# A graph network kernel: dense nodes of the last round around the gathered part of their own chunk, and scatter indices staged by VectorE

## The edit

In the last gather round a step now does `nodes_1` of chunk c, the gathered part of chunk c, and `nodes_2` of chunk c; in the last chunk both halves of the nodes come before the gathered part. ScalarE, TensorE and SyncE follow: SyncE loads a chunk of nodes one step ahead, ScalarE does its whole share of the network ahead of `spread` and of the root of the gathered layernorm. In the output stage the copy of the scatter indices moves from GpSimd to VectorE, and two waits of GpSimd ahead of it go. The other three rounds keep their order.

```diff
--- before.py
+++ after.py
@@ -231,6 +231,8 @@
         QE = 4
 
         def ln_no(r, side, c0):
+            if r == R0 + 3:
+                return ln_base[r] + 3 * c0 + ("NSn" if c0 < NCH - 1 else "NnS").index(side)
             if r in ALL_NODES and side == "n":
                 return ln_base[r] + 3 * c0 + (3 if c0 < NCH - 1 else 2)
             if r in ALL_NODES:
@@ -308,11 +310,13 @@
                 sp.wait_ge(tout_dma, i * 32 + 16 * (NCH * (r - R0) + c + 1))
                 sp.sem_inc(tout_free, 1)
 
-            def step(r, i, c):
+            def step(r, i, c, more=True):
                 s = c % 2
                 at = bass.ds(i * (2 * W) + c * W, W)
-                if r in ALL_NODES:
+                if r == R0:
                     load_nodes(s, r, i, c)
+                elif r == R0 + 3 and more:
+                    load_nodes(1 - s, r, i, c + 1)
                 if r == R0 + 1:
                     sp.wait_ge(td_free, i * 2 + (c + 1))
                     sp.nop(nofuse=True)
@@ -325,25 +329,31 @@
                     sp.dma_start(eat[s], cols_of(ea_pad)[:, at]).then_inc(td_dma, 16)
                     sp.wait_ge(td_dma, i * 64 + (16 * NCH + 32 * (c + 1)))
                     sp.sem_inc(td_full, 1)
+                if r == R0 + 3 and not more:
+                    store_nodes(s, r, i, c)
                 if r != R0 + 1:
                     store_sums(r, i, c)
                 elif c:
                     store_sums(r, i, c - 1)
-                if r in ALL_NODES and c:
+                if r == R0 and c:
                     store_nodes((c - 1) % 2, r, i, c - 1)
+                elif r == R0 + 3 and more:
+                    store_nodes(s, r, i, c)
                 sp.nop(nofuse=True)
 
             for r in range(R0, ROUNDS):
                 if r == R0:
                     sp.wait_ge(added, PUSHES)
+                if r == R0 + 3:
+                    load_nodes(0, r, 0, 0)
                 step(r, 0, 0)
                 with sp.Fori(0, PAIRS - 1) as i:
                     step(r, i, 1)
                     step(r, i, 2)
-                step(r, 0, NCH - 1)
+                step(r, 0, NCH - 1, False)
                 if r == R0 + 1:
                     store_sums(r, 0, NCH - 1)
-                if r in ALL_NODES:
+                if r == R0:
                     store_nodes(1, r, 0, NCH - 1)
 
             def load_sage(i, c):
@@ -524,16 +534,9 @@
                 pool.wait_ge(carry_done, 16 * (r - R0 + 1))
 
             pool.wait_ge(dn_out, 16 * 2 * NCH)
-            pool.wait_ge(idx_staged, NCH * 5 + 2)
-            for s in range(2):
-                pool.wait_ge(g_full[s], 16 * CC * PAIRS * 5)
 
             def put_rows(i, c):
                 s = c % 2
-                if c >= 2:
-                    pool.wait_ge(out_dma[s], i * (16 * CC) + 16 * CC)
-                    pool.nop(nofuse=True)
-                st.done(pool.tensor_copy(idxst[s][:, :], sidx[:, bass.ds(i * 2 * CC + c * CC, CC)]))
                 pool.wait_ge(rows_ready, i * 2 + (c + 1))
                 pool.nop(nofuse=True)
                 for k in range(CC):
@@ -544,10 +547,8 @@
             put_rows(0, 0)
             put_rows(0, 1)
             with pool.Fori(0, PAIRS - 1) as i:
-                st.loop(i, 2)
                 put_rows(i, 2)
                 put_rows(i, 3)
-            st.end(PAIRS - 1, "out rows")
             for s in range(2):
                 pool.wait_ge(out_dma[s], 16 * CC * PAIRS)
 
@@ -648,7 +649,18 @@
                 nc.scalar.activation(v3(tout[c % 2], F), sc[c % 2].rearrange("p (f t) -> p t f", t=CC),
                                      ACT.Copy).then_inc(tout_ready, 1)
 
-            def step(r, i, c):
+            def step(r, i, c, more=True):
+                if r == R0 + 3:
+                    ln(r, i, c, "N")
+                    sage(mm_base[r], i, c)
+                    if not more:
+                        ln(r, i, c, "n")
+                    spread(c, i)
+                    ln(r, i, c, "S")
+                    store(r, i, c)
+                    if more:
+                        ln(r, i, c, "n")
+                    return
                 spread(c, i)
                 ln(r, i, c, "S")
                 if c:
@@ -670,11 +682,12 @@
                 with act.Fori(0, PAIRS - 1) as i:
                     step(r, i, 1)
                     step(r, i, 2)
-                step(r, 0, NCH - 1)
-                sage(mm_base[r], 0, NCH - 1, 1)
+                step(r, 0, NCH - 1, False)
+                if r != R0 + 3:
+                    sage(mm_base[r], 0, NCH - 1, 1)
                 if r == R0 + 1:
                     store(r, 0, NCH - 1)
-                if r in ALL_NODES:
+                if r == R0:
                     ln(r, 0, NCH - 1, "n")
             with act.Fori(0, PAIRS) as i:
                 for s in range(2):
@@ -799,10 +812,10 @@
                     for s in range(2):
                         sage(mm_base[r], i, s, MM[r] == "S")
                 sage(mm_base[r], 0, NCH - 2, MM[r] == "S")
-                if r != R0 + 1:
+                if r in (R0, R0 + 2):
                     carries(r)
                 sage(mm_base[r], 0, NCH - 1, MM[r] == "S")
-                if r == R0 + 1:
+                if r in (R0 + 1, R0 + 3):
                     carries(r)
 
         @block.vector
@@ -1158,7 +1171,7 @@
                 dve.wait_ge(arow_free, i * 2 + (n + 1))
                 copy(aidxst[s][:, :], aidx[r][:, of(i, c)]).then_inc(aidx_staged, 1)
 
-            per = {0: 44, 1: 7, 2: 7, 3: 29, 4: 17, 5: 23, 6: 29, 7: 12}
+            per = {0: 44, 1: 7, 2: 7, 3: 29, 4: 17, 5: 23, 6: 29, 7: 13}
             with dve.Fori(0, PAIRS) as i:
                 st.loop(i, 2 * per[0])
                 push(0, i, 0)
@@ -1212,6 +1225,10 @@
                     done(V.tensor_copy(state[:, :], sc[s].rearrange("p (f t) -> p f t", t=CC)[:, :, CC - 1]))
                     dve.sem_inc(scan_done, 1)
 
+                if r == R0 + 3:
+                    nodes_1(s, i, ALL_NODES[r] + c, ln_at("N"), mm_base[r] + c)
+                    if not more:
+                        nodes_2(s, i, ln_at("n"), mm_base[r] + c)
                 if c < NCH:
                     cols = off(1)
                     X, D, wb = v3(xs[:, off(F)], F), v3(xd[:, off(F)], F), bc(wt[:, cols], F)
@@ -1245,7 +1262,10 @@
                         scan(c)
                     if r != R0 + 1 and c == NCH - 1:
                         carry_on(r)
-                if c:
+                if r == R0 + 3:
+                    if more:
+                        nodes_2(s, i, ln_at("n"), mm_base[r] + c)
+                elif c:
                     if r == R0 + 1:
                         sage_root(v3(xs[:, prev], F), 1, i * (2 * QE) + (QE * (mm_base[r] + c) + 2), msg_tf)
                         scan(c - 1)
@@ -1253,7 +1273,7 @@
                         sage_root(v3(xd[:, prev], F), None, i * (2 * QE) + (QE * (mm_base[r] + c) + 2))
                     else:
                         nodes_2((c - 1) % 2, i, ln_at("n", c - 1), mm_base[r] + c - 1)
-                if c < NCH and r in ALL_NODES:
+                if c < NCH and r == R0:
                     nodes_1(s, i, ALL_NODES[r] + c, ln_at("N"), mm_base[r] + c)
                 elif c < NCH and r == R0 + 1:
                     dve.wait_ge(td_full, i * 2 + (c + 1))
@@ -1276,8 +1296,9 @@
                     step(r, i, 1)
                     step(r, i, 2)
                 st.end(PAIRS - 1, f"round {r}")
-                step(r, 0, NCH - 1)
-                step(r, 0, NCH)
+                step(r, 0, NCH - 1, False)
+                if r != R0 + 3:
+                    step(r, 0, NCH)
                 if r == R0 + 1:
                     carry_on(r)
 
@@ -1298,6 +1319,7 @@
                 done(V.tensor_tensor(D, D, v3(eat[s], F), ALU.add))
                 if c >= 2:
                     dve.wait_ge(out_dma[s], i * (16 * CC) + 16 * CC)
+                done(copy(idxst[s][:, :], sidx[:, of(i, c)]))
                 done(V.tensor_tensor(v3(g[s][:, 0:W], F), D, v3(fin[s], F), ALU.add))
                 dve.sem_inc(rows_ready, 1)
                 dve.sem_inc(td_free, 1)
```

## What the kernel has to compute

```python
h = maximum(_layernorm(x), 0);  x = x + L0(h, edge_weight, src, dst, 3)
h = maximum(_layernorm(x), 0);  x = x + L1(h, edge_index, W1_l, b1, W1_r, W2_l, b2, W2_r)
h = maximum(_layernorm(x), 0);  x = x + L2(h, edge_attr_32, eps, src, dst)
h = maximum(_layernorm(x), 0);  x = x + L3(h, edge_index, edge_weight)
# L0: three times  X = segment_sum(w * X[src], dst)
# L1: conv = mean(x[src]) @ W_l + b + x @ W_r;  conv(relu(conv(x)))
# L2: (1 + eps) * x + segment_sum(relu(x[src] + edge_attr), dst)
# L3: segment_sum(x[src] * w, dst)
```

## Baseline

| what | value |
|---|---|
| median of 3 runs | 5755.11 us (5754.7 to 5756.1) |
| the profiled execution's own time | 5753.97 us |
| its span | 5752.3 us |
| GpSimd busy | 4192.0 us (73%) |
| VectorE busy | 2984.0 us (52%) |
| ScalarE busy | 782.4 us (14%) |
| TensorE busy | 2250.0 us (39%) |
| granted TensorE clock, mean | 0.565 |

### Its profile

The page is one execution under the profiler, slowest core; times in us unless marked ns, Lnnn a source line. Parts: engine busy times, 40 slices in busy tenths (PEclk is TensorE's granted clock), DMA queues, the critical chain, the costliest instruction groups (busy, mean ns, idle before and its releaser), DMA issues. The chain is left out here.

```text
span 5752.3 us, 44720 instructions
## 1 busy us (share of the span) xinstructions
PE 2250.0 (39%) x10655; PEld 1866.2 (32%) x10655; DVE 2984.0 (52%) x5918; ACT 782.4 (14%) x1610; POOL 4192.0 (73%) x3563
## 2 busy tenths in 40 slices
PE   5553546453776534766602223333233322220000
PEld 3332545452765534655501222222122212210000
DVE  8776564643333313333207886555466668884331
ACT  4442000000000000000001221122122212220000
POOL 6774677776788885888887776777577767755777
PEclk8776555555555555555555556666555556555555
DMA  5111333343223222332222221111111112212110
GB/s 175 39 39 40 76 63 64 70 80 58 27 28 28 22 9 32 34 28 22 15 20 73 76 76 50 51 51 51 35 47 51 50 43 64 64 54 68 48 48 9
DMA packets 294590, 283.91 MB, mean 49 GB/s; under 512 B 214186, under 2 KB 246352, under 8 KB 294400
## 3 DMA queue, kind: packets, MB, share of 16 engines
q0 software_dynamic: 245280, 63.27, 13.8%
q1 hardware_dynamic: 41040, 174.91, 8.6%
q10 hardware_dynamic: 8192, 44.96, 2.1%
HBM read 155.39 MB, written 135.27 MB: 51 GB/s over the span
## 5 line engine op out<-in xcount | busy, mean ns | idle before, releaser
L478 POOL DMA_INDIRECT adds<-xs,aidxst x1176 | 1842.1, 1566 | 605.4 <-issue 474.5
L450 POOL DMA_INDIRECT g<-sums,idxst x1176 | 1171.5, 996 | 381.7 <-issue 381.7
L782 PE MATMUL m<-xs 128*128 128x32 f32 x2352 | 723.4, 401 | 466.6 <-DVEq L1157 242.1
L782 PEld LDWEIGHTS m<-xs 128*128 128x128 f32 x2352 | 640.6, 332 | 483.4 <-DVEq L1157 253.4
L785 PE MATMUL m<-xs 128*128 128x32 f32 x2352 | 722.5, 401 | 0.0
L785 PEld LDWEIGHTS m<-xs 128*128 128x128 f32 x2352 | 642.5, 333 | 0.0
L695 PE MATMUL tp<-identx,ah 128*128 128x128 f32 x784 | 178.5, 382 | 1152.7 <-DVE ah L1067 1152.6
L695 PEld LDWEIGHTS tp<-identx,ah 128*128 128x128 f32 x784 | 145.7, 208 | 1222.8 <-DVE ah L1067 1160.0
L776 PE MATMUL tp<-identx,srcst 128*128 128x128 f32 x1176 | 315.3, 431 | 572.0 <-DVE srcst L875 392.8
L540 POOL DMA_INDIRECT out_dram<-g,idxst x392 | 396.5, 1011 | 151.1 <-issue 123.7
L701 PE MATMUL m<-hid,wts 128*128 128x512 f32 x448 | 306.3, 776 | 488.4 <-ACT hid L564 488.4
(11 more groups left out here) (200 smaller groups left out, 4313.7 us busy)
## 6 DMA issues: line engine op xcount, KB each, us to landing
adds<-late SPq DMA_DIRECT2D x32, 788.0 KB, 3.7
adds<-dl ACTq DMA_DIRECT2D x28, 896.0 KB, 4.2
g<-adds SPq DMA_DIRECT2D x28, 896.0 KB, 4.6
dl<-adds SPq DMA_DIRECT2D x28, 896.0 KB, 4.6
sums<-late SPq DMA_DIRECT2D x56, 448.0 KB, 2.5
adds<-xs,aidxst POOLq DMA_INDIRECT x1176, 3.0
g<-sums,idxst POOLq DMA_INDIRECT x1176
e<-sums SPq DMA_DIRECT2D x42, 448.0 KB, 3.5
```

Source lines behind the costliest of these rows:

```text
L450: pool.indirect_dma_start(g[s][:, k * width:(k + 1) * width], None, tab, bass.IndirectOffsetOnAxis(idxst[s][:, k:k + 1], 0)).then_inc(g_fu ...
L478: pool.indirect_dma_start(adds[r][:, :], bass.IndirectOffsetOnAxis(aidxst[s][:, k:k + 1], 0), arow[s][:, k * F:(k + 1) * F], None, bounds_ ...
L782: nc.tensor.matmul(m2[:, k * F:(k + 1) * F], sel[:, k * P:(k + 1) * P], amsg[:, k * F:(k + 1) * F], start=True, stop=False)
```

## A guess before measuring

GpSimd's gathers pace the last round until VectorE's stall makes it slower; GpSimd bounds the scatter stage. First scatter +9.5 us, boundaries -11 us, sum about -1.5 us: 5753.5 us, range 5738 to 5768.

## Timing with the edit

The edit hardly moved the run time (-0.24%).

| | before | after |
|---|---|---|
| median of 13 runs | 5754.99 us (5752.15 to 5757.57) | 5742.59 us (5737.98 to 5745.02) |
| ratio | | 0.9976, interval [0.9968, 0.9985] |
| the profiled execution's own time, span | 5753.97, 5752.3 us | 5737.98, 5736.4 us |
| first gathered chunk of the last round is taken up | 4658.81 us | 4654.16 us |
| from there to the first output scatter | 554.0 us | 548.0 us |

The change made the kernel 12.4 us faster, some 0.2 per cent. The last two lines of the table are free of that: 6.0 and 5.3 us, 11.3 us together.

The account below looks back on a forecast made before the run.

Parts of the forecast that it names:

- no visible change: Whole kernel: the forecast's main case, about -1.5 us to 5753.5 us, chance 0.62; faster had 0.25, slower 0.13.
- ScalarE does all its network share ahead of the root, so VectorE stalls, 4.8 us a chunk: Last gather round: the root comes about 11.5 us in, VectorE reaches the reciprocal at 6.7 us, so it stalls 4.8 us.
- A chunk takes 39.3 us instead of 36.7, and VectorE is 26 us behind by chunk 12: Last gather round: 34.5 + 4.8 = 39.3 us a chunk; from the third chunk VectorE falls back 2.6 us each.
- The way to slower that the forecast named: Last round's loop: network chain 1.3 us longer when uninterrupted, in each of some 12 chunks, 5769 us; slower had chance 0.13.
- From the start of chunk 12 (5125.6) to the first scatter (5222), some 96 us: Last round's end: chunks 12 and 13 until 5200, then about 22 us to the first scatter, 9.5 us later than before.
- Without its index copy GpSimd saves 10 to 11 us over 13 boundaries: Scatter stage: VectorE copies indices a chunk ahead, so each boundary idles 0.3 us like between columns, saving about 0.8 us.

## Review

### Why the time fell by 12.4 us where almost nothing was forecast

The main cause is the sum of two gains of about equal size. The last round reaches the first output scatter 6.0 us sooner (548.0 us instead of 554.0 from its first gathered chunk), because the halves of the dense nodes that stood behind the last gather now lie ahead of its use. From the start of chunk 12 (of 0 to 13) to the first scatter that took 19.3 us off (94.5 us instead of 113.8), and VectorE's slower pace up to chunk 12 gave 13.3 of them back. With the order changed alone the kernel took 5752.0 us against 5757.5, and the scatter stage kept its length. The scatter stage is 5.3 us shorter (527.0 us instead of 532.3), because GpSimd no longer stops for its index copy at chunk boundaries; with the index copies moved alone the kernel took 5747.3 us, with 5.9 us off that stage. By their medians the two parts brought 5.4 and 10.1 us, each give or take some 5 us. The forecast was 5753.5 us, 1.5 us under the kernel before, with 0.62 on no visible change; 5742.6 us lies in its range of 5738 to 5768, near the fast end. Its steps:

1. *ScalarE does all its network share ahead of the root, so VectorE stalls, 4.8 us a chunk.* The mechanism is right: the waits for the root grew from 16.6 us to 55.7 us in the round. It was shown by putting the root back between the two halves of that share: the wait fell to 0.39 us a time, chunk 12 began 440.7 us after chunk 0 (440.2 before, 453.5 with the change), and the kernel took 5727.3 us, 30.2 us under the kernel before.

2. *A chunk takes 39.3 us instead of 36.7, and VectorE is 26 us behind by chunk 12.* This term was mis-sized. Chunk 12 began 453.5 us after chunk 0 instead of 440.2, 13.3 us behind. From chunk 3 to chunk 12 a chunk took 38.1 us (4764.57 to 5107.64). The wait was 3.5 to 3.8 us in most chunks and 4.2 to 5.1 in others, and it was full only from the fourth chunk on. Its mean was 4.0 us, of which 0.39 was there before, so 3.6 us were new where 4.8 was counted: 34.5 + 3.6 = 38.1. The forecast took the network's length from the round's last chunk, 10.2 us, a slow specimen. From chunk 3 to chunk 12 ScalarE's share ends 8.5 to 8.9 us after TensorE begins in six chunks (4993.51 to 5002.04 in one) and 9.4 to 10.1 in four (5068.79 to 5078.92). The way to slower that the forecast named, a network chain 1.3 us longer in the loop, did not come: the chain was shorter there. The windows of two such chunks show the granted clock of TensorE, the number ahead of the DMA share:

```profile
4993.00:5003.00 10.00, 9.31 (x50) 7.12 (x50) 6.28 (x11) 5.55 (x10) 7.57 (x8) 0.83 0.08 13
5068.00:5080.00 12.00, 10.91 (x50) 7.84 (x50) 6.48 (x12) 5.73 (x10) 9.21 (x10) 0.71 0.08 12
```

TensorE, each time after 28.5 us of idling, starts with eight transposes in 1.97 us. In the short case the next four take 0.60 us, in the long one 1.06. In narrower windows the granted clock of the short case is 0.50 up to 4995.4 us and 1.00 from 4996.9, that of the long case 0.50 up to 5075.0 and 1.00 from there:

```profile
4993.51 1.97 PE L708 MATMUL tp<-identx,ah 128*128 128x128 f32 x8 [28.52 <-DVE ah L1080]
4995.31 1.68 PE L714 MATMUL m<-hid,wts 128*128 128x512 f32 x2
4996.83 0.60 PE L708 MATMUL tp<-identx,ah 128*128 128x128 f32 x4
```

```profile
5068.79 1.97 PE L708 MATMUL tp<-identx,ah 128*128 128x128 f32 x8 [28.50 <-DVE ah L1080]
5070.60 2.07 PE L714 MATMUL m<-hid,wts 128*128 128x512 f32 x2
5072.46 1.06 PE L708 MATMUL tp<-identx,ah 128*128 128x128 f32 x4
```

3. *From the start of chunk 12 (5125.6) to the first scatter (5222), some 96 us.* It took 94.5 us (5107.64 to 5202.14). Right within 2 us: the last chunk's exposed network was 10.0 us where 11 was counted. With the drift half as large, the first scatter came 6.0 us earlier instead of 9.5 later. This is the larger error, 15.5 us.

4. *Without its index copy GpSimd saves 10 to 11 us over 13 boundaries.* Half of it came, 5.3 us. The gaps gave even more than forecast: GpSimd's idle time ahead of scatters fell by 12.7 us (151.1 to 138.4), 10.9 of them behind the first scatter, and its copies there, some 2.7 us, were gone. But the scatters' busy time rose by 8.3 us (396.5 to 404.8), and 10.9 + 2.7 - 8.3 leaves 5.3. The step that failed is that a boundary would then cost what lies between two columns. VectorE begins to fill a buffer just when its scatters have landed, so its row write and the next operation start at the boundary; before, GpSimd's gap covered part of that time, and behind 9 of the 13 boundaries none of the next four scatters was longer than 1.1 us (behind 2 now); what those 52 took beyond 0.97 us each grew from 3.2 to 10.7 us. Now a scatter begun inside the write lasts until 0.85 us after it, 1.83 us instead of 0.97. With VectorE's index copy left out (later chunks scattered with the indices of the first two) the stage was only 1.7 us shorter, and that scatter still took 1.53 us: the copy is the lesser part, the burst is the greater.

The two errors had opposite signs: 15.5 us too late at the first scatter, 5.7 us too much taken off the scatter stage (11 us in the sum, 5.3 measured). Their net, 9.8 us, is nearly all of the 10.9 us by which the time lies below the forecast. That they partly cancelled was luck: with the first error alone the kernel would have come out 15.5 us under the forecast, at 5738.0 us, the very edge of the range.

What stays open: by their medians the parts sum to 15.5 us and the whole is 12.4, and the stages ahead of the last round, which none of the kernels changes, began it between 4654.2 and 4664.5 us in the six profiles. No run tells why these stages vary. Nor was VectorE's burst moved on purpose by more than the copy's 0.2 to 0.3 us; that the burst lengthens the scatters is read from how their ends follow its operations.

### What to carry to other kernels

When work is moved to fill a wait, look at every engine's queue and not only at the one that waited. A short operation that others need (here a 0.3 us root) must not be put behind a long chain, and the slack to compare with is that of the slower engine's pace. Take a duration for a loop from inside the loop, from several passes, since TensorE's clock made the same chain 8.5 or 10.1 us long. And when a gap is taken off the bounding engine, ask what other engine's work ran inside that gap: its cost moves into the next instructions.

### What the runs showed of the hardware

A GpSimd scatter that begins while VectorE runs an operation with two inputs in SBUF ends, where it is lengthened, 0.83 to 0.91 us after that operation's end: it is 1.83, 1.53 and 1.23 us long instead of 0.97, in kernels with and without the index copy. Two scatters of the kernel before that began in the middle of a reduction, which has one input, took 0.97 us (5376.19 and 5528.58). One that begins first is not slowed: in the kernel before, a scatter at 5251.69 takes 0.98 us, and VectorE's row write begins at 5251.77. That write takes its usual 1.09 us all the same.

The Trainium skill, page "SBUF — State Buffer", section "Who interferes with whom", states that a VectorE instruction with two SBUF inputs contends with a GpSimd instruction that reads SBUF. By that rule, the trace agrees: the scatters read their index list from SBUF, and they are the ones that grow. It states too that issue order decides who blocks; here this shows on the scatters' side only, as the write begun inside a scatter was not longer. The same section infers that `tensor_tensor` leaves descriptor generation alone; for these indirect scatters the 1.53 us with no index copy near shows otherwise, and the measurement decides.

TensorE's granted clock rose from 1.2 GHz to the 2.4 GHz level within the same burst at different places after the same 28.5 us of idling: means of 0.83 and 0.71 over the two windows above.
